# Another order of transfers and maxima in a causal attention, and of the weight loads of the stage after it

## The diff under test

In the first half of a unit only the first 8 of the jobs for the maxima of the next unit are done; the rest of the first half's jobs (three MAX and the NEGATE) are done at the beginning of the second half, ahead of the jobs of that half. SHIFT of the first half moves from slot 2 to slot 9 of the second half, and the transfers of the shift rows are jobs of their own (SHIFT_ROW). All twelve STACK transfers are issued in the second half, in pairs from slot 8 to slot 18, behind SPREAD and SUMS. RECIP and BACK of the second half move from slot 25 to 20, SPREAD from 30 to 27, NORM from 22 to 14, and in the first half NORM moves from 9 to 5 and SUMS from 6 to 7. The tile of the sums is 32x64 in place of 128x16, and the four transfers of SPREAD, to 16 partitions each, are one to 128 partitions. In stage 2 the four weight loads come in another order, each with a semaphore, and each user waits for its own.

```diff
@@ -110,8 +111,17 @@
     yield lambda: o.add("NEGATE", g=g, half=half)
 
 
+def maxima_by_half(o, maxi):
+
+    if maxi is None:
+        return [], []
+    jobs = [*max_jobs(o, maxi, 0, 1), *max_jobs(o, maxi, 1, 1)]
+    return jobs[:EARLY], jobs[EARLY:]
+
+
 def step(o, g, maxi, prep, next_ln, outs, turns):
 
+    maxima_of = maxima_by_half(o, maxi)
 
     for half in range(NH):
 
@@ -119,25 +129,24 @@
         if half == 0:
             if prep is not None:
                 side += [(0, "QK", dict(g=prep, half=0)), (4, "PART", dict(g=prep, half=0)),
-                         (8, "QK", dict(g=prep, half=1)), (12, "PART", dict(g=prep, half=1)),
-                         *((13 + s, "STACK", dict(g=prep, s=s)) for s in range(3))]
+                         (8, "QK", dict(g=prep, half=1)), (12, "PART", dict(g=prep, half=1))]
             if g > 0 or outs:
-                side += [(6, "SUMS", dict(g=(g - 1) % G, half=1)), (15, "RECIP", {}), (15, "BACK", {}),
-                         (9, "NORM", dict(g=(g - 1) % G, half=0))]
-            side.append((5, "SHIFT", dict(g=g, half=1)))
+                side += [(7, "SUMS", dict(g=(g - 1) % G, half=1)), (15, "RECIP", {}), (15, "BACK", {}),
+                         (5, "NORM", dict(g=(g - 1) % G, half=0))]
+            side += [(5, "SHIFT", dict(g=g, half=1)), (7, "SHIFT_ROW", dict(g=g, half=1))]
             if g == 0 and outs:
                 side += [(12 + 3 * i, "OUT", dict(pair=i, late=True)) for i in range(2)]
             if next_ln:
                 side += [(1 + 2 * i, "STAT", dict(i=i)) for i in range(TT)]
         else:
-            side += [(6, "SUMS", dict(g=g, half=0)), (25, "RECIP", {}), (25, "BACK", {}), (30, "SPREAD", {})]
+            side += [(6, "SUMS", dict(g=g, half=0)), (20, "RECIP", {}), (20, "BACK", {}), (27, "SPREAD", {})]
             if g > 0 or outs:
-                side += [(3, "SPREAD", {}), (22, "NORM", dict(g=(g - 1) % G, half=1))]
+                side += [(3, "SPREAD", {}), (14, "NORM", dict(g=(g - 1) % G, half=1))]
             if maxi is not None:
-                side.append((2, "SHIFT", dict(g=maxi, half=0)))
+                side += [(9, "SHIFT", dict(g=maxi, half=0)), (9, "SHIFT_ROW", dict(g=maxi, half=0))]
             if prep is not None:
                 side.append((28 if g == 1 else 4, "VALUES", dict(g=prep)))
-                side += [(1 + 4 * (s - 3), "STACK", dict(g=prep, s=s)) for s in range(3, SLOTS)]
+                side += [(8 + 2 * s, "STACK", dict(g=prep, s=s)) for s in range(SLOTS)]
             if next_ln:
                 side.append((3, "RSTD", {}))
                 side += [(5 + 2 * i, "LN", dict(first=2 * i, tiles=2)) for i in range(4)]
@@ -149,7 +158,7 @@
                 side += [(28 + 3 * i, "OUT", dict(pair=2 + i, late=True)) for i in range(2)]
         side.sort(key=lambda job: job[0])
         kts = list(key_tiles(half))
-        maxima = list(max_jobs(o, maxi, half, 1)) if maxi is not None else []
+        maxima = maxima_of[half]
         every, slots = len(maxima), GROUP * len(kts)
         for i in range(len(kts)):
             for h in range(GROUP):
@@ -238,6 +247,7 @@
         for job in max_jobs(o, 0, half, 0):
             job()
     o.add("SHIFT", g=0, half=0)
+    o.add("SHIFT_ROW", g=0, half=0)
     return o
 
 
@@ -400,8 +410,8 @@
             shift_row = sb("shift_row", [SHIFT * GROUP, HALF], bf16)
             mask = sb("mask", [P, P], bf16)
             identb = sb("identb", [P, P], bf16)
-            sums = sb("sums", [P, HALF // 32], f32)
-            rsum = sb("rsum", [P, HALF // 32], f32)
+            sums = sb("sums", [8 * GROUP, HALF // 8], f32)
+            rsum = sb("rsum", [8 * GROUP, HALF // 8], f32)
             rsum_row = sb("rsum_row", [GROUP, HALF], f32)
             rsum_b = sb("rsum_b", [P, HALF], f32)
             on = sb("on", [P, G, N], f32)
@@ -484,9 +494,9 @@
                             for dst, which, row in ((qs, Q_PARTS[s], 0), (ks, K_PARTS[s], P // 2)):
                                 sp.dma_start(dst[DH * s:DH * (s + 1), w["g"], :, :],
                                              part[which][row:row + P // 2, w["g"] % 2, :]).then_inc(stacked, 16)
-                        if kind == "SHIFT":
-
-                            sp.wait_ge(prep_drained, before("prep", w, 1, 2))
+                        if kind == "SHIFT_ROW":
+
+                            sp.wait_ge(prep_drained, before("prep", w, 1, 1))
                             for r in range(SHIFT):
                                 sp.dma_start(qs[STACK + r:STACK + r + 1, w["g"], :, half_of(w)],
                                              shift_row[GROUP * r:GROUP * (r + 1), :]).then_inc(shifted, 16)
@@ -494,19 +504,17 @@
 
                             sp.wait_ge(o_evacuated, before("EVAC", w, 1, 1))
                             wait(sp, rsum_done, before("RECIP", w))
-                            sp.dma_start(sums[:, :], on[DH:P:32, w["g"], half_of(w)].rearrange("p (j e) -> p j e", j=32)).then_inc(sums_in, 16)
+                            sp.dma_start(sums[:, :], on[DH:P:32, w["g"], half_of(w)].rearrange("p (j e) -> p j e", j=8)).then_inc(sums_in, 16)
                         if kind == "BACK":
 
                             sp.wait_ge(rsum_done, before("RECIP", w))
-                            wait(sp, sums_spread, before("SPREAD", w, 16 * GROUP))
-                            sp.dma_start(rsum_row[:, :].rearrange("p (j e) -> p j e", j=32), rsum[:, :]).then_inc(rsum_back, 16)
+                            wait(sp, sums_spread, before("SPREAD", w, 16))
+                            sp.dma_start(rsum_row[:, :].rearrange("p (j e) -> p j e", j=8), rsum[:, :]).then_inc(rsum_back, 16)
                         if kind == "SPREAD":
 
                             sp.wait_ge(rsum_back, before("BACK", w, 16))
                             wait(sp, normed, before("NORM", w))
-                            for h in range(GROUP):
-                                sp.dma_start(rsum_b[32 * h:32 * h + DH, :],
-                                             rsum_row[h:h + 1, :].unsqueeze(1).to_broadcast([1, DH, HALF])).then_inc(sums_spread, 16)
+                            sp.dma_start(rsum_b[:, :], rsum_row[:, :].unsqueeze(1).to_broadcast([GROUP, 32, HALF])).then_inc(sums_spread, 16)
 
                 run(sp, work)
 
@@ -705,7 +713,7 @@
                             apart(dve)
                             dve.reciprocal(rsum[:, :], sums[:, :]).then_inc(rsum_done, 1)
                         if kind == "NORM":
-                            dve.wait_ge(sums_spread, before("SPREAD", w, 16 * GROUP))
+                            dve.wait_ge(sums_spread, before("SPREAD", w, 16))
                             dve.tensor_tensor(on[:, w["g"], half_of(w)], on[:, w["g"], half_of(w)], rsum_b[:, :],
                                               ALU.mult).then_inc(normed, 1)
                         if kind == "OUT":
@@ -864,7 +872,7 @@
             rows_ps = pb("rows_ps", [P, 2, HALF])
             out_ps = pb("out_ps", [P, 2, HALF])
 
-            weights_in = sem("weights2_in")
+            wk_in, wq_in, wvT_in, w2_in = (sem(f"{name}_in") for name in ("wk2", "wq2", "wvT2", "w2"))
             const_pool = sem("const2_pool")
             const_dve = sem("const2_dve")
             stats_done = sem("stats2a_done")
@@ -913,8 +921,10 @@
 
             @block.sync
             def _(sp):
-                for dst, src in ((wq_sb, wq2), (wk_sb, wk2), (wvT_sb, wvT2), (w2_sb, w2)):
-                    sp.dma_start(dst[:, :, :], src).then_inc(weights_in, 16)
+                sp.dma_start(wk_sb[:, :, :], wk2).then_inc(wk_in, 16)
+                sp.dma_start(wq_sb[:, :, :], wq2).then_inc(wq_in, 16)
+                sp.dma_start(w2_sb[:, :, :], w2).then_inc(w2_in, 16)
+                sp.dma_start(wvT_sb[:, :, :], wvT2).then_inc(wvT_in, 16)
 
             @block.gpsimd
             def _(pool):
@@ -1104,7 +1114,7 @@
                         if kind == "MIX":
 
                             pe.wait_ge(gram_out, before("MIX", w, KT, KT + 1))
-                            pe.wait_ge(weights_in, 16 * 4)
+                            pe.wait_ge(wk_in, 16)
                             pe.wait_ge(chain_out, before("MIX", w, 4, 1))
                             for i in range(KT):
                                 for k in range(KT):
@@ -1112,6 +1122,7 @@
                                                     wk_sb[0:TALL[k], k, :], start=k == 0, stop=k == KT - 1)
                             ins.then_inc(chain_filled, 1)
                         if kind == "SCORES":
+                            pe.wait_ge(wq_in, 16)
                             pe.wait_ge(chain_out, before("SCORES", w, 4, 2))
                             for m in range(KT):
                                 for k in range(KT):
@@ -1126,6 +1137,7 @@
                                 ins = transpose(chain_ps[0:KD, KD * m:KD * (m + 1)], attend[:, m, :], ident[0:KD, 0:KD])
```

(3 more changed lines are left out.)

## The computation

```python
h = jnp.take(weight, x, axis=0)                       # (8, 1024, 192)
# stage 1, causal attention, 12 heads of 16, on _layernorm(h)
scores = jnp.einsum('bhid,bhjd->bhij', q, k) * norm
scores = jnp.where(causal, scores, -jnp.inf)
attn = jax.nn.softmax(scores, axis=-1)
out = jnp.einsum('bhij,bhjd->bhid', attn, v)
h = h + jnp.einsum('bsd,od->bso', out, Wo)
# stage 2, channel attention, on _layernorm(h)
Q, K, V = jnp.split(x @ W1_w + W1_b, 3, axis=-1)      # heads are taken over channels
w = jax.nn.softmax(q @ k / jnp.sqrt(N), axis=-1)
a = (w @ v).reshape(B, N, h * dh) @ W2_w + W2_b
# stage 3: global layer norm, top-2 of 8 experts, global layer norm, h = h + ...
```

## Baseline

| | before |
|---|---|
| median of 3 runs | 1838.71 us (1838.4 to 1839.18) |
| the profiled execution, its own time | 1846.88 us |
| its span in the profile | 1845.1 us |
| PE busy | 1695.0 us, 92% |
| DVE busy | 1035.2 us, 56% |
| ACT busy | 854.3 us, 46% |
| mean granted clock of PE, full speed 1 | 0.946 |
| DMA queue q1 | 77.01 MB, 32.5% of 16 engines |

### Its profile

The page is one execution under the profiler, slowest core; times in us unless marked ns, Lnnn a source line. Parts: engine busy times, 40 slices in busy tenths (PEclk is TensorE's granted clock), DMA queues, the critical chain, the costliest instruction groups (busy, mean ns, idle before and its releaser), DMA issues. The chain is left out here.

```text
span 1845.1 us, 28981 instructions
## 1 busy us (share of the span) xinstructions
PE 1695.0 (92%) x10362; PEld 1097.4 (59%) x10362; DVE 1035.2 (56%) x2275; ACT 854.3 (46%) x1883; POOL 426.5 (23%) x437
## 2 busy tenths in 40 slices
PE   4789899999999999999999779888699999999998
PEld 2234344453544444535444268887599999999994
DVE  4676577766777777677778236765422332223215
ACT  1165466565665665666656522333233433333331
POOL 3265321212222212122221122211202220222020
PEclk9699899999999998999999988998699999999998
DMA  2555555545444555454454300000312210222004
GB/s 56 69 80 78 70 48 53 52 45 45 43 43 49 48 53 50 47 45 43 42 50 37 14 14 1 1 1 1 106 32 65 64 46 18 64 64 57 8 1 137
DMA packets 78192, 84.92 MB, mean 46 GB/s; under 512 B 26258, under 2 KB 51220, under 8 KB 78068
## 3 DMA queue, kind: packets, MB, share of 16 engines
q1 hardware_dynamic: 74996, 77.01, 32.5%
q0 software_dynamic: 3072, 6.30, 1.6%
HBM read 31.75 MB, written 6.29 MB: 21 GB/s over the span
## 5 line engine op out<-in xcount | busy, mean ns | idle before, releaser
L621 ACT ACTIVATE prob<-score_ps 128x512 f32<-128x512 f32 (+3 forms) x1152 | 509.1, 493 | 364.6 <-PE score_ps L786 360.4
L688 DVE TENSOR_REDUCE maxima<-max_ps 128x1 f32<-128x512 f32 (+3 forms) x912 | 552.7, 652 | 199.9 <-PE max_ps L769 173.2
L764 PE MATMUL max_ps<-ks,qs 96*128 96x512 bf16 (+3 forms) x1152 | 364.4, 341 | 36.2 <-DVE maxima L688 23.6
L786 PE MATMUL score_ps<-qs,ks 98*128 98x512 bf16 (+3 forms) x1152 | 365.4, 337 | 6.3 <-DMA qs<-shift_row 3.2
L573 POOL TENSOR_SCALAR_AFFINE_SELECT prob<-prob 128x512 f32<-128x512 f32 x192 | 126.5, 659 | 668.4 <-ACT prob L621 668.3
L1639 PE MATMUL z_ps<-pj,act_h 128*128 128x192 f32 x1536 | 278.2, 326 | 0.0
L1406 ACT ACTIVATE act_h<-fc_ps,fcb 128x512 f32<-128x512 f32 x192 | 131.9, 687 | 312.7 <-PE fc_ps L1626 312.6
L786 PEld LDWEIGHTS score_ps<-qs,ks 98*128 98x128 bf16 x1152 | 103.6, 99 | 271.3 <-ACT prob L621 170.9
L1639 PEld LDWEIGHTS z_ps<-pj,act_h 128*128 128x128 f32 x1536 | 256.3, 189 | 12.7
L804 PE MATMUL o_ps<-prob,v 128*17 128x512 f32 (+3 forms) x2304 | 247.4, 502 | 8.6 <-POOL prob L573 8.0
L1626 PE MATMUL fc_ps<-x1T,fc_high 128*128 128x512 f32 x576 | 223.1, 442 | 5.2 <-DVE fc_low L1485 5.2
(11 more groups left out here) (179 smaller groups left out, 1823.6 us busy)
## 6 DMA issues: line engine op xcount, KB each, us to landing
qs<-part SPq DMA_DIRECT2D x144, 128.0 KB, 5.2
ks<-part SPq DMA_DIRECT2D x144, 128.0 KB, 5.7
pj<-in_pj_w SPq DMA_DIRECT2D x16, 576.0 KB, 5.6
rsum_b<-rsum_row SPq DMA_DIRECT2D x192, 32.0 KB
fc_raw<-in_fc_w SPq DMA_DIRECT2D x16, 384.0 KB, 3.6
fc_raw<-in_fc_w SPq DMA_DIRECT2D x32, 192.0 KB, 3.7
out_rows<-nrm SPq DMA_DIRECT2D x16, 384.0 KB, 3.1
qs<-shift_row SPq DMA_DIRECT2D x96, 4.0 KB
```

What stands on the lines that cost most here:

```text
L621: act.activation(prob[:, w["before"].get("BLOCK", 0) % PROBS, w["h"], c:HALF], score_ps[:, w["before"].get("SCORE", 0) % SCORE_BANKS, c:HALF],
L688: dve.tensor_reduce(maxima[:, w["t"], w["h"]:w["h"] + heads, w["c"]:w["c"] + 1].rearrange("p h c -> p (h c)"), max_ps[:, n % MAX_BANKS, 0: ...
L764: ins = pe.matmul(max_ps[:, n % MAX_BANKS, keys * i:keys * (i + 1)], qs[0:STACK, w["g"], w["h"] + i, P * w["t"]:P * (w["t"] + 1)], ks[0:ST ...
L786: pe.matmul(score_ps[:, w["before"].get("SCORE", 0) % SCORE_BANKS, c:HALF], ks[:, w["g"], w["h"], P * w["kt"]:P * (w["kt"] + 1)], qs[:, w[ ...
```

## Expected

Stage 1 was taken as bound by PE, working without a gap except once per sequence. The terms summed as 1838.7 - 36 - 5 - 2 + 3 = 1799 us, with a range from 1783 to 1824 us.

## Timing with the edit

Run time went up by 9.0%.

The kernel after the change takes 2004.81 us (median of 4 runs, 1999.7 to 2008.62), the kernel before 1838.56 us in the same comparison: a ratio of 1.0903, 95% interval 1.0878 to 1.0929. It is 166 us slower.

A forecast was written before the change was run, and what follows sets the result against it.

The forecast's parts named there:

- the broadcast of the reciprocals (SPREAD): In the tail: one issue for SPREAD in place of four brings some 2 us.
- Moving the transfers of the sums ahead of the large ones: Stage 1, sequence ends: SPREAD and SUMS ahead of STACK recover 36 us, three quarters of 45 to 50 us lost.
- The weight loads of stage 2: Stage 2 start: `wk_sb` loaded first and waited for alone brings back about 5 us of PE's 6.93 us wait.
- The three maxima moved to the second half: Stage 1, second halves: three MAX jobs load DVE where it is already busy 12.00 of 15 us, costing 3 us.
- The way to a slower kernel that was named: Stage 1: late STACK transfers delay the next unit's first MAX about 2 us in 23 units, about 1860 us; slower 0.07.

## Review

### Why the prediction was wrong

The prediction had 1799 us, a gain of 40; the kernel takes 2004.8, a loss of 166.

**The step that failed is the one on the broadcast of the reciprocals (SPREAD).** It said that one issue in place of four brings some 2 us in the tail, and it had no cost for the transfer itself. Some 2 us is what the issue instructions differ by, 2.45 us for four and 0.6 for one. The bytes were left out: the new form writes all 32 partitions of each head and not 16, so 256 KB to 128 partitions in place of 128 KB to 64. The trace of the kernel before had the rate in it, 27 GB/s while its last SPREAD ran, at a DMA share of 0.75. At that rate 128 KB take 5 us and 256 KB 10, and what was measured from the first issue to the multiplication that waits for it (NORM) went from 6.5 to 12.5 us. In the tail itself, where the gain was to be, this is a loss.

**The slower broadcast is the main cause of the outcome.** With the old SPREAD alone put back into the kernel after the change it took 1808.4 us, 1.4% less than before and inside the predicted range of 1783 to 1824 us; with the new SPREAD alone put into the kernel before it took 1994.6 us, 158 us more than it. With all else as after the change, four transfers of 32 copies took 1935.9 us and one transfer of 16 copies 1825.8 (one run each), so that doubling the bytes is the larger part (128 us with four transfers, 179 with one) and joining the transfers the smaller (about 20 us at 128 KB, where the joined form also wrote other partitions, and 69 at 256 KB).

**How 6 us become 166.** There are 48 SPREADs, and 48 times the 6.1 us between the old form and the new one (6.4 and 12.5 us, all else as after) is 292 us. A part of that is hidden: DVE stood 221 us at NORM in stage 1, where it had stood 28 before. DVE takes its work in order, so meanwhile it could not reduce the row maxima; PE filled the three banks of `max_ps` and then stood too. PE has 118 us more of idle time in stage 1. Of these 56 are waits for the maxima (22.2 to 78.4 us). Another 32 (3.3 to 35.5 us) are waits of the output projection, seven in all, for a subtraction of DVE (`rest`); in one of them, 4.77 us long, DVE came to it late, after standing 5.88 us at NORM, and for the other six this is not shown. 14 are waits for the last NORMs of the stage themselves (6.1 to 20.1 us). After the stop of 5.5 us the granted clock was 0.50, the level of 1.2 GHz, for some 6 us (329 to 335 us in the trace), and over stage 1 PE's products, the same in number, were busy 44 us longer. 118 + 44 = 162 us is the loss of stage 1; the rest of the kernel gives 3 us back, which makes the 159 us between the two profiled executions (the medians are 166 apart). The change had also moved NORM close behind SPREAD, from slot 9 to 5 and from 22 to 14. That did no harm with 128 KB. With 256 KB the new order took 2004.8 us and the old one 1994.6; whether the nearer NORM makes this difference was not tested, and the intervals of the two ratios to the kernel before overlap.

**Moving the transfers of the sums ahead of the large ones: the mechanism held, the size was too large.** The prediction had 36 us back from the stops at the end of each sequence, where DVE stood at transfers queued behind the large ones. With the old SPREAD put back, PE's wait for the maxima is 2.0 us where it was 22.2, and the kernel gains 28 us by the medians, some 22 of them in stage 1, where the prediction had 33 (36 less the 3 below). The two traces have stage 1 33 us shorter, but that of the kernel before is 8 us longer than its median. This kernel has all the rest of the change in it, so the moved transfers are not told apart from the other moves of the order. The split was off as well: it was to be about half idle time and half clock, and in the traces it is 5 us of idle time and 28 of clock. The waits for the maxima, 22 of the 53 us that PE idled in stage 1 before, went nearly all, but others came in their place, so PE still idles 48 us, now in shorter pieces, and the granted clock of stage 1 is 0.99 where it was 0.96. The Trainium skill, *TensorE: Matmul & The Clock Gate*, "Part 1: The HAM clock gate", says that a gate sets TensorE's clock by how busy it has been; this case's traces agree, with 0.50 behind the 5.5 us stop and 1.00 where the idle time is in small pieces.

**The weight loads of stage 2: right.** The prediction had 5 us back from waiting for the first weights alone. The wait of 6.93 us became 0.18, and from the first weight's issue to the end the kernel is 3.3 us shorter after the change and 6.0 us with the old SPREAD.

**The three maxima moved to the second half: 3 us of loss were allowed.** No run moves them alone, so this stays open. With the old SPREAD, PE's new waits in stage 1 were 6.2 us for the normalized rows and some 6 us more for the mask of POOL (6.9 to 12.7), and the waits for the maxima themselves grew no longer.

**The way to a slower kernel that was named did not happen.** The twelve large transfers, issued from slot 8 of the second half, were to come too late for the next unit's first product. PE waited 0.6 us for them in all of stage 1, and with the old SPREAD no such wait shows.

**Where the transfers run.** The DMA share while a SPREAD is alone is 0.22 to 0.23 of 16 engines with one transfer, 3.7 engines, and 0.74 to 0.88 with four. The Trainium skill, *DMA: Bandwidth & Descriptors*, "Rules for kernel authors", says that an outermost dimension of fewer than 16 confines a transfer to at most that many engines; the trace agrees, since the joined transfer begins with a dimension of 4. It does not follow that the number of engines sets the time. The measurement is 24 GB/s on four engines and 26 to 28 GB/s on the share of 0.74 to 0.88. What sets the rate of 24 to 28 GB/s stays open; that all copies of a head are read from one row of one partition is the guess that fits, and no run here tried another source.

### What to carry to other kernels

Fewer transfer instructions are not less transfer: when transfers are joined, count the bytes that the new shape writes, and take their rate from the trace of the same transfer, not from that of others. A transfer that an in-order engine waits for is paid for at every use, once its slack is used up, with PE's clock on top: here 6.1 us more in each of 48 transfers became 196 us of the kernel, 4.1 us for each. When a change bundles a reordering with a reshaping, price each by itself: here the new order and the new weight loads together were worth 28 us, and the reshaped broadcast cost 196.

### What was not expected of the hardware

- Copying four rows to many partitions runs at 24 to 28 GB/s, while a stretch of mostly STACK transfers in the kernel with the old SPREAD put back reached 110 GB/s at a DMA share of 0.93. Four engines do it nearly as fast as a share of 0.74 to 0.88 of sixteen, in which each engine then moves about 2 GB/s.
- The queue can stand behind such a transfer: the two issues of the shift rows took 1.33 us at 317.27 us in the kernel before, with no SPREAD under way, and 6.59 us at 320.56 us in the kernel after, while the SPREAD issued at 315.86 us was under way.
- The mean clock of a stage can be raised with its idle time left nearly as it is: 53 us of idle time at 0.96 before, 48 us at 0.99 with the new order and the old SPREAD. Over whole executions the clock was 0.949 to 0.956 in seven runs of the kernel before and 0.964 to 0.969 in four of this one.
